# Reordering x's transposes, y's sum and ScalarE's work in the node part of a graph-network kernel

## The diff under test

Only the order in `nodes` of three engines changes. TensorE does x's transposes (tile n+4) as the first work of unit n, ahead of `update1`, instead of between `update1` and `update2`. VectorE does y's sum, its statistics and both aggregates ahead of u, and the last sum (`ob`) between u and uTl. ScalarE normalises x at the head of the unit, does y's normalisation straight after mish, then `x_high` for tile n+5 (one tile further than before, turned by TensorE in the next unit), and u's high part last. No operation is added or removed.

```diff
 # ScalarE
             def nodes(j, b):
                 for q in range(S):
                     n, k = S * j + q, q % 2
+                    if has_x(j, q, 5):
+                        c, w = slot(b, q, 5)
+                        f = (q + 3) % S
+                        act.wait_ge(s["xf_done"], n + 2)
+                        nc.scalar.activation(xraw[:, c, w, :], xraw[:, c, w, :], ACT.Identity, bias=shift[:, f, 0:1],
+                                             scale=rstd[:, f, 0:1]).then_inc(s["xn_done"], 1)
                     if has(j, q, 0):
                         act.wait_ge(s["nz_up"], n + 1)
...
-                    if has_x(j, q, 4):
-                        c, w = slot(b, q, 4)
-                        x_high(c, w, n + 5)
-                    if has(j, q, 0):
                         act.wait_ge(s["ne_done"], n + 1)
...
-                    if has_x(j, q, 5):
...
-                    if has(j, q, 0):
-                        act.wait_ge(s["u_done"], n + 1)
...
-                        nc.scalar.activation(uTh[:, b, q, :], u[:, k, :], ACT.Copy).then_inc(s["ut_hi"], 1)
                     if has(j, q, -6):
                         m, w, f = n - 6, (q - 6) % S, (q + 3) % S
                         act.wait_ge(s["yf_done"], m + 1)
...
+                    if has_x(j, q, 5):
+                        x_high(*slot(b, q, 5), n + 6)
+                    if has(j, q, 0):
+                        act.wait_ge(s["u_done"], n + 1)
...
+                        nc.scalar.activation(uTh[:, b, q, :], u[:, k, :], ACT.Copy).then_inc(s["ut_hi"], 1)
 # VectorE
-                    if has(j, q, 0):
-                        dve.wait_ge(s["nr_done"], n + 1)
...
-                        nc.vector.scalar_tensor_tensor(u[:, k, :], ...).then_inc(s["u_done"], 1)
-                    if has_x(j, q, 6, PRE + 2):
-                        wait_apart(dve, s["xs_done"], n + 7)
-                        nc.vector.bn_aggr(mv[:, q, 0, :], stats[:, q, 0, :]).then_inc(s["xv_done"], 1)
                     if has(j, q, -5):
...
                         nc.vector.tensor_tensor(yb[:, w, :], banks[5 + w % 2][0:P, :], xnb[:, c, w, :], ALU.add).then_inc(s["y_added"], 1)
                         dve.wait_ge(s["y_added"], m + 1)
                         nc.vector.bn_stats(stats[:, q, 1, :], yb[:, w, :]).then_inc(s["ys_done"], 1)
-                    if has(j, q, 0):
-                        dve.wait_ge(s["ut_hi"], n + 1)
-                        nc.vector.tensor_tensor(uTl[:, b, q, :], ...).then_inc(s["ut_lo"], 1)
+                    if has_x(j, q, 6, PRE + 2):
+                        wait_apart(dve, s["xs_done"], n + 7)
+                        nc.vector.bn_aggr(mv[:, q, 0, :], stats[:, q, 0, :]).then_inc(s["xv_done"], 1)
                     if has(j, q, -5):
                         wait_apart(dve, s["ys_done"], m + 1)
                         nc.vector.bn_aggr(mv[:, q, 1, :], stats[:, q, 1, :]).then_inc(s["yv_done"], 1)
+                    if has(j, q, 0):
+                        dve.wait_ge(s["nr_done"], n + 1)
...
+                        nc.vector.scalar_tensor_tensor(u[:, k, :], ...).then_inc(s["u_done"], 1)
                     if has(j, q, -7):
...
                         nc.vector.tensor_tensor(ob[:, c, w, :], banks[7][0:P, :], ob[:, c, w, :], ALU.add).then_inc(s["o_added"], 1)
+                    if has(j, q, 0):
+                        dve.wait_ge(s["ut_hi"], n + 1)
+                        nc.vector.tensor_tensor(uTl[:, b, q, :], ...).then_inc(s["ut_lo"], 1)
 # TensorE
             def nodes(j, b):
                 for q in range(S):
                     n = S * j + q
+                    if has_x(j, q, 4):
+                        c, w = slot(b, q, 4)
+                        pe.wait_ge(s["xn_done"], n + 5)
+                        pe.wait_ge(s["xt_lo"], n + 4)
+                        turn_tile(4, xraw[:, c, w, :], "xt_up")
                     if has(j, q, 0):
                         pe.wait_ge(s["xt_lo"], S * (j + 1))
...
                         update1(b, q)
-                    if has_x(j, q, 4):
-                        c, w = slot(b, q, 4)
-                        pe.wait_ge(s["xn_done"], n + 5)
-                        pe.wait_ge(s["xt_lo"], n + 4)
-                        turn_tile(4, xraw[:, c, w, :], "xt_up")
```

More of the change, by code:

```diff
@@ L1090, in nodes @@
                         nc.scalar.activation(mish[:, k, :], mish[:, k, :], ACT.Exp, scale=-1.0).then_inc(s["nr_done"], 1)
-                    if has_x(j, q, 5):
[L1092 to L1096, removed]
+                    if has(j, q, -6):
+                        m, w, f = n - 6, (q - 6) % S, (q + 3) % S
+                        act.wait_ge(s["yf_done"], m + 1)
+                        nc.scalar.activation(yb[:, w, :], yb[:, w, :], ACT.Identity, bias=shift[:, f, 1:2],
+                                             scale=rstd[:, f, 1:2]).then_inc(s["yn_done"], 1)
+                    if has_x(j, q, 5):
+                        x_high(*slot(b, q, 5), n + 6)
                     if has(j, q, 0):
@@ L1102, in nodes @@
                         nc.scalar.activation(uTh[:, b, q, :], u[:, k, :], ACT.Copy).then_inc(s["ut_hi"], 1)
[L1103 to L1107, removed]
                     if isinstance(j, int) and j == 1 and q == 0:
@@ L1661, in nodes @@
                         nc.vector.bn_stats(stats[:, q, 1, :], yb[:, w, :]).then_inc(s["ys_done"], 1)
-                    if has(j, q, 0):
-                        dve.wait_ge(s["ut_hi"], n + 1)
-                        nc.vector.tensor_tensor(uTl[:, b, q, :], u[:, k, :], uTh[:, b, q, :].bitcast(f32),
-                                                ALU.subtract).then_inc(s["ut_lo"], 1)
+                    if has_x(j, q, 6, PRE + 2):
+                        wait_apart(dve, s["xs_done"], n + 7)
+                        nc.vector.bn_aggr(mv[:, q, 0, :], stats[:, q, 0, :]).then_inc(s["xv_done"], 1)
                     if has(j, q, -5):
@@ L1668, in nodes @@
                         nc.vector.bn_aggr(mv[:, q, 1, :], stats[:, q, 1, :]).then_inc(s["yv_done"], 1)
+                    if has(j, q, 0):
+                        dve.wait_ge(s["nr_done"], n + 1)
+                        if has(j, q, -2):
+                            dve.wait_ge(s["ut_lo"], n - 1)
+                        nc.vector.scalar_tensor_tensor(u[:, k, :], mish[:, k, :], 1.0, banks[q][:, 0:R], ALU.subtract, ALU.mult,
+                                                       reverse0=True).then_inc(s["u_done"], 1)
                     if has(j, q, -7):
@@ L1674, in nodes @@
                         nc.vector.tensor_tensor(ob[:, c, w, :], banks[7][0:P, :], ob[:, c, w, :], ALU.add).then_inc(s["o_added"], 1)
+                    if has(j, q, 0):
+                        dve.wait_ge(s["ut_hi"], n + 1)
+                        nc.vector.tensor_tensor(uTl[:, b, q, :], u[:, k, :], uTh[:, b, q, :].bitcast(f32),
+                                                ALU.subtract).then_inc(s["ut_lo"], 1)
                     if isinstance(j, int) and j == 0:
```

## What the kernel has to compute

```python
src, dst = (edge_index[0], edge_index[1])
edge_feat = jnp.concatenate([x[src], x[dst], edge_attr], axis=-1)
h = mish(edge_feat @ W1 + b1)
messages = mish(h @ W2 + b2)
agg = jax.ops.segment_sum(messages, dst, num_segments=x.shape[0])
u = mish(jnp.concatenate([x, agg], axis=-1) @ W3 + b3)
out = u @ W4 + b4
y = x + out
mu = jnp.mean(y, axis=-1, keepdims=True)
var = jnp.mean(jnp.square(y - mu), axis=-1, keepdims=True)
return (y - mu) * jax.lax.rsqrt(var + LN_EPS) * gamma + beta
...
x = x + _L0_gnn_ref(_layernorm(x, axis=-1), edge_index, edge_attr_64, ...)
x = x + _L0_ffn_ref(_layernorm(x, axis=-1)[None], ...)[0]
```

## The kernel as it stood

| what | before |
|---|---|
| median of 3 runs | 1248.39 us (1248.01 to 1249.44) |
| the profiled execution: its time, its span | 1249.74 us, 1248.0 us |
| busy in the span: TensorE, weight loads, VectorE, ScalarE, GpSimd | 1139.3, 911.7, 818.5, 852.5, 621.1 us |
| busy from 860 to 940 us, in the same order | 80.00, 65.88, 58.44, 63.54, 63.49 us |
| granted TensorE clock from 860 to 940 us | 1.00 |
| busy from 700 to 720 us, the first units: TensorE | 17.52 of 20 us |
| busy from 1220 to 1230 us, the last ones: TensorE, GpSimd | 7.74, 9.29 of 10 us |

### Profiler output for the unedited kernel

How to read it: one execution, slowest core, us unless ns; L and a number is a source line. 1 busy time by engine, 2 the same in 40 slices (tenths; PEclk the granted TensorE clock), 3 DMA queues, 4 the chain that set the end, 5 groups by cost and what they waited for, 6 DMA issues and landing times.

```text
span 1248.0 us, 18868 instructions
## 1 busy us (share of the span) xinstructions
PE 1139.3 (91%) x5343; PEld 911.7 (73%) x5343; DVE 818.5 (66%) x1640; ACT 852.5 (68%) x1376; POOL 621.1 (50%) x743
## 2 busy tenths in 40 slices
PE   0569999999999999999569899999999999999994
PEld 0458888888888888877234578888888888888872
DVE  2556677576675766556536677777777777777763
ACT  0567677686776867655327688787877887787861
POOL 4421415324143241212100458777877877787777
PEclk9779999999999999998659999999999999999998
DMA  6599614234142341143530355556666465665433
GB/s 176 176 331 314 179 32 94 58 69 97 29 95 57 70 96 27 25 116 58 100 74 1 110 138 160 139 156 170 171 173 158 138 179 155 187 168 139 129 108 97
DMA packets 85821, 154.42 MB, mean 124 GB/s; under 512 B 45505, under 2 KB 48775, under 8 KB 78018
## 3 DMA queue, kind: packets, MB, share of 16 engines
q1 hardware_dynamic: 51214, 122.96, 35.1%
q0 software_dynamic: 34560, 30.90, 12.3%
HBM read 100.68 MB, written 52.97 MB: 123 GB/s over the span
## 4 chain that ended last, share of the span: by engine, by line
PE 85%; ACT 4%; DVE 4%; POOL 3%; DMA 2%; issue 2%; SPq 0%; POOLq 0%; DVEq 0%; ACTq 0%
PE bank L1699 34%; PE bank L1966 17%; PE bank L1741 17%; PE bank L1703 6%; PE bank L1962 3%; PE bank L2018 1%; PE bank L1917 1%; PE bank L1908 1%; DMA rows<-in_x_dram,dst_cur 1%; PE bank L1767 1%; POOL yb L778 1%; POOL rows L692 1%; PE bank L1768 1%; POOL ob L783 1%; DMA tmp<-in_L_gnn_W_dram 1%
## 5 line engine op out<-in xcount | busy, mean ns | idle before, releaser
L702 POOL DMA_INDIRECT message_sums<-zsum,sum_row_i x36 | 73.6, 2045 | 204.2 <-DMA message_sums<-zsum,sum_row_i 152.0
L1741 PE MATMUL bank<-fTh,W1h 128*128 128x500 f32 x360 | 140.6, 391 | 12.9 <-DVE W1l L1136 12.9
L1699 PE MATMUL bank<-W4h,uTh 128*125 128x512 f32 x320 | 132.2, 413 | 0.0
L1966 PE MATMUL bank<-xTh,W3ah 128*128 128x500 f32 x320 | 130.6, 408 | 0.0
L794 POOL TENSOR_TENSOR xnb<-xraw,b_bc 125x512 f32<-125x512 f32 x80 | 103.8, 1298 | 52.1 <-DVE Pex L1543 52.1
L1699 PE MATMUL bank<-W4h,uTl 128*125 128x512 f32 x320 | 126.2, 394 | 0.0
L1699 PE MATMUL bank<-W4l,uTh 128*125 128x512 f32 x320 | 126.1, 394 | 0.0
L1741 PE MATMUL bank<-fTh,W1l 128*128 128x500 f32 x320 | 125.5, 392 | 0.0
L1741 PE MATMUL bank<-fTl,W1h 128*128 128x500 f32 x320 | 125.3, 392 | 0.0
L1966 PE MATMUL bank<-xTh,W3al 128*128 128x500 f32 x320 | 125.1, 391 | 0.0
L1966 PE MATMUL bank<-xTl,W3ah 128*128 128x500 f32 x320 | 124.4, 389 | 0.0
(11 more groups left out here) (285 smaller groups left out, 3258.8 us busy)
## 6 DMA issues: line engine op xcount, KB each, us to landing
message_sums<-b_bc SPq DMA_DIRECT2D x20, 1024.0 KB, 10.3
xraw<-in_x_dram SPq DMA_DIRECT2D x40, 448.0 KB
agg<-message_sums SPq DMA_DIRECT2D x20, 896.0 KB
ob<-in_x_dram SPq DMA_DIRECT2D x20, 896.0 KB
out_dram<-ob SPq DMA_DIRECT2D x20, 896.0 KB
steps_in<-sums_by_time SPq DMA_DIRECT2D x60, 62.5 KB
attr<-in_edge_attr_dram SPq DMA_DIRECT2D x20, 125.0 KB
drow_i<-in_dst_dram SPq DMA_DIRECT2D x10, 244.1 KB
```

The lines of the kernel that those rows point to most:

```text
L702: nc.gpsimd.indirect_dma_start(message_sums[:, :], bass.IndirectOffsetOnAxis(ap=(sum_row_last if last else sum_row_i)[:, q:q + 1], axis=0) ...
L1699: op = nc.tensor.matmul(to, l, r, start=(m == 0), stop=(m == len(passes) - 1))
L1741: op = nc.tensor.matmul(banks[m][:, 0:R], l, r, start=(n == 0), stop=(n == len(passes) - 1))
L1966: op = nc.tensor.matmul(banks[m][:, 0:R], l, r, start=False, stop=(n == len(passes) - 1))
```

## Forecast, written ahead of the run

The prediction took TensorE to bound the node part, busy for all 80 us from 860 to 940. Start +3.4, end -0.8 and steady units 0 to a few tenths gave about +2.6 us: 1251.0 us, range 1246.0 to 1254.0.

## Timing with the edit

New time over old: 1.0129, so slower.

The changed kernel takes 1265.24 us (median of 4 runs, 1264.30 to 1265.71) against 1248.91 us (4 runs); the ratio is 1.0129, with a 95% interval of 1.0113 to 1.0145. The profiled execution took 1265.66 us, its span is 1263.9 us. Lines of the changed `nodes` have moved by a few, so that in the new kernel the transposes of x are L1701, agg's L1960 and the products of update1 L1964.

The account below looks back on a forecast made before the run.

Parts of the forecast that it names:

- slower as the likeliest of the three: Whole kernel: chances given were faster 0.14, same 0.38, slower 0.48.
- the term for the steady units: Steady units of the node part: the later u leaves 0.2 to 2 us of slack before TensorE; 0 to a few tenths.
- the term for the start: Start of the node part: update1 of unit 1 queues behind x's waiting transposes, +3.1, and some +0.3 at the first flag.
- the gain of 0.8 us at the end: Kernel end: y summed ahead of u, variance straight after the statistics, so GpSimd's closing chain begins earlier; estimated -0.8 us.
- Eight transposes in a row save nothing: TensorE's queue: x's transposes moved ahead of agg's make a block of eight; late start of the next product only shifted, no gain.

## Looking back

### Why the prediction was wrong

The forecast was 1251.0 us (1246.0 to 1254.0), slower as the likeliest of the three; measured were 1265.24 us. The direction was right and the size was not: the term for the steady units, 0 to a few tenths, measured 7.9 us, the term for the start, 3.4 us, measured 6.4, and the gain of 0.8 us at the end did not come.

**The main cause.** The change costs 14.5 us in the node part: 7.9 us in the steady windows (four of the pipeline's 80 units each), where one subtraction of VectorE, for the low part of the differential equation's steps, takes 2.11 instead of 1.05 us, and 6.4 us in the first seven units, where TensorE waits for ScalarE and then runs for a while at half its clock. With GpSimd's three passes held back until that subtraction is done, the loss of the steady windows was 0.4 us and the kernel took 1254.48 us; with only the first window put back into the old order, the loss of the first seven units was 0.7 us and the kernel took 1260.36 us; with both it took 1252.03 us.

**What held.** The steady part is bound by TensorE (80 of 80 us busy before) and units that don't stall take 6.6 us in both kernels. Eight transposes in a row save nothing: 0.42 + 0.35 us and 0.31 us to the next product. So there was nothing to win in the queue, and any wait was a loss.

**The step that failed first: "In the steady units the later u leaves 0.2 to 2 us of slack ..., so 0 to a few tenths there".** This lets the chain that closes a window (u, its copy, the steps' high part, the steps' low part, x's low part, TensorE's transposes) keep the durations of the kernel before, 1.05 us for the steps' subtraction among them. With y ahead of u, GpSimd gets y's variance earlier and begins its passes while VectorE still has u's and the steps' subtractions ahead. 19 of the 20 subtractions then ran beside a pass and took 1.95 to 2.16 us; before, none of 20 did. The slack itself was there: with GpSimd held back and the subtraction at 1.05 us, x's low part was done 0.4 to 1.0 us ahead of TensorE's transposes. The 1.06 us more use it up, and TensorE lost 0.2 to 0.8 us at the head of each window, 7.5 of the 7.9 us. A duration from the trace holds only beside the neighbours that it was measured with.

The Trainium skill ("GPSIMD Engine Reference", section 8, Key points) says that GpSimd shares its SBUF interfaces with VectorE, with contention for VectorE's instructions that have two SBUF inputs or run in a two-port mode. The trace agrees: the two operations of VectorE with both inputs in SBUF, this subtraction and the one for u's low part (`uTl`), took 2.11 instead of 1.05 and up to 1.82 instead of 0.66 us beside a pass of 125x512, and the subtraction for x's low part, with one input in PSUM, took 0.68 us under the same pass. That the interface is the cause is the page's explanation; the runs show only that the meeting is.

**The term that was too small: the start, +3.4 us forecast, 6.4 measured.** That update1 (a unit's transposes of agg and its twelve products) would queue behind transposes that wait for ScalarE was right, and so was the wait (4.27 us in unit 1) and its price: 3.1 of the 4.7 us lost by the end of unit 1's update1 are update1 itself. What was missing is the clock. Behind the waits of 4.27 and of 1.96 us the granted clock was 0.83 and 0.75 (696 to 704 us), 0.74 and 0.83 (724 to 732 us), against 1.00 before, and products started 0.42 instead of 0.23 us apart. In unit 1 it took 4.71 us from agg's transposes over update1 to the next work, where 3.14 is usual, and unit 5 took 7.92 instead of 6.38 us without a wait inside: together 3.1 us, about what the term lacked. With only the first window in the old order the clock stayed at 1.00 and the loss there was 0.7 us.

How far this belongs to the order stays open. All four traces with x's transposes at the head of TensorE's first units show one drop or more. Of four with TensorE's old order in the first window, three show none; in the fourth, with both repairs, the clock fell to 0.50 twice, once behind a wait of 2.84 us that was 2.86 us long in the kernel before and left the clock there at 1.00. The Trainium skill ("TensorE: Matmul & The Clock Gate", Part 1) has the throttled state as the default that activity releases. The traces agree in so far as the drops come behind waits.

**The end, -0.8 us forecast, 0.1 to 0.2 us lost.** The forecast read GpSimd's closing chain as beginning at 1216.33, 2 us behind the statistics. In the trace before it begins with the factors (`var_eps`) at 1215.14, and the variance stood only 0.5 us behind the statistics. That half microsecond was gained: y's variance came straight behind its statistics, and the factors of that tile began 0.5 us earlier, counted from TensorE's last unit. Y's sum itself came no earlier, as it stood behind the steps' subtraction, 1.95 us long there. Then uTl met GpSimd's pass (1.79 instead of 0.66 us), GpSimd's next pass took 1.61 instead of 1.29 us, and the sum of the next tile stood behind uTl, so that its factors began 0.2 us later than before. With GpSimd held, the end gained 0.2 us.

**What I had not looked at: the closed chains.** TensorE's part alone took 1341.59 us, and the change without VectorE's part 1341.29 us, 7.7 and 7.9 us a unit. As the timelines of these two show, with transposes at the head of TensorE's unit ScalarE must normalise x ahead of mish (else update1, mish, x and the transposes close a chain of 7.7 us), and with x ahead of mish VectorE must take y ahead of u (else mish, u, y's aggregate, GpSimd's factors and x close one of 7.9 us). The last of these moves is what set GpSimd against the subtraction: with VectorE's part alone its median was already 1.44 us, and the kernel took 1258.58 us.

**What else is in the measured difference.** The differential equation ahead of the node part ended 1.46 us later in the trace after, and between 2.57 us earlier and 0.74 us later in those of the three kernels with a repair, with the same code there. The traces show where: 1.0 of the 1.46 us is there at TensorE's first instruction, at 31.5 us, and the two kernels with GpSimd held gain 2.6 and 2.7 us between 580 and 653 us, where their granted clock (574 to 654 us) was 0.66 and 0.68 and that of the others 0.64. Why the clock differed there stays open; executions of the kernel before alone range from 1247.43 to 1252.04 us.

### What to carry to other kernels

When an engine's order is changed, check which operations of the other engines will now run beside each other, and price those of VectorE with two SBUF inputs higher wherever a GpSimd pass can fall on them, here by 1.1 us (1.05 to 2.11, 0.68 to 1.8) beside passes of 1.3 us; a wait of GpSimd, where it has slack, is a cheap remedy. In a pipeline that one engine saturates, work put at the head of its queue must be ready before the unit before it ends: follow the chain from that work back to itself, and see that it closes in less than the unit. At a start, price a wait of TensorE at more than its length, as its products may run at half the clock for some time behind it, though here not behind every wait.

### What the hardware showed that I had not expected

- VectorE's subtraction 32x500 with both inputs in SBUF: 1.05 us alone, 2.11 us beside GpSimd's elementwise passes. GpSimd pays too: its pass of 1.30 us took 1.78 us. uTl, 128x500, took 0.66 us alone and 1.79 to 1.82 us when it fell almost wholly under such passes. Beside GpSimd's operations of 125x1 the subtraction took its 1.05 us in the kernel before.
- VectorE and GpSimd show 39.8 and 40.5 us more busy time with the same instructions. In the node part VectorE's subtraction has 19.7 us of it and uTl 7.5; of GpSimd's, the small `shift` has 30.6, as it reads 0.78 instead of 0.27 us where it falls on uTl, and the last pass (`ob`) 10.3. Busy time is no measure of work here.
- The clock can fall or hold behind the same wait: behind 3.31 us of TensorE waiting at the same place it was 0.50 in one kernel and 1.00 in another, with the same `nodes` of TensorE, VectorE and ScalarE.
